# Transposed query, key and maxima rows moved within SBUF without a DRAM buffer, and a reordered last slot

**Trace summary.** How to read it: one execution, slowest core, us unless ns; L and a number is a source line. 1 busy time by engine, 2 the same in 40 slices (tenths; PEclk the granted TensorE clock), 3 DMA queues, 4 the chain that set the end, 5 groups by cost and what they waited for, 6 DMA issues and landing times.

```text
span 2480.4 us, 52415 instructions
## 1 busy us (share of the span) xinstructions
PE 1943.3 (78%) x16390; PEld 1247.7 (50%) x16391; DVE 1708.2 (69%) x4514; ACT 1356.6 (55%) x2969; POOL 1328.3 (54%) x1808
## 2 busy tenths in 40 slices
PE   3678778787877569996588888888888888888453
PEld 1455555555555359996244444444444444444232
DVE  3567777777777432221689999889999999997222
ACT  1245554455555334443377777777777777776311
POOL 1145555555555521112247777777767777665645
PEclk6799998889999879998599999999999999999766
DMA  6122322222222123442222222222222222221143
GB/s 188 50 75 67 84 83 65 81 70 84 66 83 80 48 92 123 121 127 76 51 56 75 80 71 69 74 76 79 68 69 78 75 79 64 60 70 44 49 146 115
DMA packets 172250, 199.26 MB, mean 80 GB/s; under 512 B 32158, under 2 KB 135918, under 8 KB 172016
## 3 DMA queue, kind: packets, MB, share of 16 engines
q1 hardware_dynamic: 157680, 165.87, 23.8%
q0 software_dynamic: 14336, 30.50, 4.0%
HBM read 120.11 MB, written 79.27 MB: 80 GB/s over the span
## 4 chain that ended last, share of the span: by engine, by line
PE 36%; DVE 18%; DMA 14%; issue 12%; ACT 7%; SPq 7%; POOL 6%; ACTq 0%; POOLq 0%; DVEq 0%
DVE MX L1345 8%; PE CS L838 5%; PE OB L855 5%; PE CS L1027 5%; PE AB L816 5%; PE AB L1015 4%; DMA max_dram<-MTS 3%; DMA QS<-max_dram 3%; SPq L480 3%; DMA parts_dram<-PARTS 3%; ACT PT L702 3%; DMA QS<-parts_dram 2%; PE AB L820 2%; SPq L475 2%; POOL QK L1638 2%
## 5 line engine op out<-in xcount | busy, mean ns | idle before, releaser
L1345 DVE TENSOR_REDUCE MX<-AB 128x2 f32<-128x512 f32 (+1 forms) x1408 | 925.5, 680 | 193.2 <-PE AB L816 90.9
L702 ACT ACTIVATE PT<-CS 128x512 f32<-128x512 f32 x1408 | 761.4, 603 | 175.1 <-PE CS L838 146.5
L838 PE MATMUL CS<-QS,KM 128*128 128x256 bf16 (+1 forms) x3072 | 528.9, 266 | 9.6 <-DMA QS<-max_dram 3.7
L816 PE MATMUL AB<-KM,QS 96*128 96x512 bf16 x1024 | 385.3, 393 | 52.6 <-DVE MX L1345 19.6
L855 PE MATMUL OB<-PT,VB 128*32 128x256 f32 (+1 forms) x6144 | 387.3, 369 | 0.0
L838 PEld LDWEIGHTS CS<-QS,KM 128*128 128x128 bf16 x3072 | 275.7, 100 | 176.3 <-ACT PT L702 45.1
L855 PEld LDWEIGHTS OB<-PT,VB 128*32 128x32 f32 x6144 | 165.7, 109 | 147.4 <-issue 68.7
L816 PEld LDWEIGHTS AB<-KM,QS 96*128 96x128 bf16 x1024 | 99.5, 97 | 188.6 <-DVE MX L1345 97.8
L1703 POOL DMA_INDIRECT xs<-H,SIDX x128 | 136.0, 1062 | 76.5 <-DVE SIDX L1438 43.2
L1648 POOL TENSOR_TENSOR RMS<-RMS,NHALF 128x32 f32<-128x32 f32 x32 | 174.5, 5452 | 2.7
L1505 DVE TENSOR_TENSOR OT<-CS,KM 128x256 f32<-128x256 f32 x71 | 30.1, 425 | 206.4 <-PE CS L1027 206.4
(11 more groups left out here) (265 smaller groups left out, 3655.6 us busy)
## 6 DMA issues: line engine op xcount, KB each, us to landing
parts_dram<-PARTS SPq DMA_DIRECT2D x192, 128.0 KB
QS<-parts_dram SPq DMA_DIRECT2D x384, 64.0 KB
MB<-mod_dram SPq DMA_DIRECT2D x64, 320.0 KB, 3.4
xs<-KM SPq DMA_DIRECT2D x32, 385.0 KB, 3.3
KU<-parts_dram SPq DMA_DIRECT2D x64, 192.0 KB
KM<-xs SPq DMA_DIRECT2D x71, 128.0 KB, 2.2
ys<-OT SPq DMA_DIRECT2D x71, 128.0 KB, 1.7
KU<-parts_dram SPq DMA_DIRECT2D x64, 128.0 KB
```

The costliest lines, as they stand in the source:

```text
L702: nc.scalar.activation(PT[:, (2 * G + kb) % 4, g0 * w:g1 * w], CS[n % 3][:, :], ACT.Exp).then_inc(e_exp.sem, 1)
L816: mm(bank[:, :].rearrange("p (j t) -> p j t", j=2), QS[0:ROWS, o, c, q * P:q * P + P], KM[0:ROWS, o, j:j + 2, c, :], start=True, stop=True ...
L838: x = mm(CS[n % 3][:, g * w:g * w + w], KM[:, o, j, c, kb * P:kb * P + P], QS[:, o, c, T - w:T], start=(g == 0), stop=bool(L), skip_group_ ...
L1345: v.tensor_reduce(dst, src, AX.X, ALU.max).then_inc(e_amax.sem, 1)
```

**Old kernel.**

- Time, median of 3 runs: 2488.13 us (2488.03 to 2491.45)
- Profiled execution: 2482.36 us, span 2480.4 us
- Busy, share of the span: PE 78%, DVE 69%, ACT 55%, POOL 54%
- Chain that ended last: PE 36%, DVE 18%, DMA 14%, issue 12%, ACT 7%, SPq 7%
- of it, by DMA: max_dram<-MTS 3%, QS<-max_dram 3%, parts_dram<-PARTS 3%, QS<-parts_dram 2%
- Mean granted TensorE clock: 0.919

**Reference program.**

```python
x = L0_attn_x                                    # 32 batches, 256 tokens, 128 features
for L in (0, 1):
    sa, ca, ga, sb, cb, gb = modulation(L)       # per batch
    h = layernorm(x) * (1 + ca) + sa
    q, k, v = h @ Wq.T, h @ Wk.T, h @ Wv.T       # L0: biases and rotary turn; 16 heads of 8
    # L0: causal softmax attention. L1: 32 score heads of 4, two for each value head:
    #     (softmax(s1) - lam * softmax(s2)) @ v, then an RMS norm per head
    x = x + ga * (attention(q, k, v) @ Wo.T)
    h = layernorm(x) * (1 + cb) + sb
    x = x + gb * experts(h)                      # L0: top 2 of 8; L1: top 1 of 8 with a capacity
return x
```

**Modification.** Split parts go from PARTS straight to KU and QS, one transfer for each of six terms and each of the two, and each part's as soon as that part is written; the turned maxima go from MTS straight to QS. In the last slot the last value products stand ahead of the turn of the negated maxima, and their evacuation ahead of the copy to MTS. In the second layer two masked copies instead of three stand ahead of the negated maxima; in the first layer the two copies stand ahead of the second part of the routing's index arithmetic.

```diff
--- before.py
+++ after.py
@@ -237,8 +237,6 @@
         TURN = [MI, OB, AB[0], AB[1]]
         XB, HB, YB = [MI, OB], [AB[0], AB[1], AB[2], CS[0]], [CS[1], CS[2]]
 
-        parts_dram = nc.dram_tensor("parts_dram", [BUFS, 2, 3, P, T], BF16, kind="Internal").ap()
-        max_dram = nc.dram_tensor("max_dram", [BUFS, 64, T], BF16, kind="Internal").ap()
         xs0 = nc.dram_tensor("xs0", [NEXP * REGION, D], F32, kind="Internal").ap()
         ys0 = nc.dram_tensor("ys0", [TILES0 * FT, D], F32, kind="Internal").ap()
         xs1 = nc.dram_tensor("xs1", [NEXP * CAP, RW], F32, kind="Internal").ap()
@@ -250,12 +248,12 @@
         e_qkps, e_cos, e_qkrot, e_sin, e_qk = (event("e_qkps"), event("e_cos", 2, 0), event("e_qkrot", 1, 0),
                                                event("e_sin", 2, 0), event("e_qk"))
         e_split = event("e_split", 4)
-        e_pout, e_qs, e_ku = event("e_pout", 3, by=16), event("e_qs", 6, by=16), event("e_ku", 3, by=16)
+        e_qs, e_ku = event("e_qs", NT, by=16), event("e_ku", NT, by=16)
         e_km = event("e_km", 2, 4)
         e_vps, e_v = event("e_vps"), event("e_v")
         e_amm, e_amax = event("e_amm", *AUNITS), event("e_amax", *AUNITS)
         e_nm, e_nmT, e_mts = event("e_nm", 3), event("e_nmT"), event("e_mts")
-        e_mout, e_min = event("e_mout", by=16), event("e_min", by=16)
+        e_min = event("e_min", by=16)
         e_cmm, e_exp = event("e_cmm", 12, 32), event("e_exp", 12, 32)
         e_pv, e_ot = event("e_pv", *GROUPS), event("e_ot", 2, 4)
         e_otT, e_tok = event("e_otT", 2, 4), event("e_tok", 2, 4)
@@ -433,12 +431,9 @@
                         n = 2 * J * NC8
                         wait(sp, e_mts, L, i, own=w_sp)
                         wait(sp, e_min, L, i - 3)
-                        sp.dma_start(max_dram[ph, 0:n, :], MTS[0:n, :]).then_inc(e_mout.sem, 16)
-                        wait(sp, e_mout, L, i, own=w_sp)
                         wait(sp, e_cmm, L, i - 3, own=w_sp)
                         sp.dma_start(QS[ROWS:ROWS + 2 * J, ph, :, :].rearrange("p c t -> p (c t)"),
-                                     max_dram[ph, 0:n, :].rearrange("(r c) t -> r (c t)", c=NC8)
-                                     ).then_inc(e_min.sem, 16)
+                                     MTS[0:n, :]).then_inc(e_min.sem, 16)
                     if s4:
 
                         b = i - 1
@@ -460,26 +455,19 @@
                         keep_x(i - 2)
                     if s1:
                         b, o = i + 2, (ph + 2) % 3
-                        wait(sp, e_split, L, b)
-                        wait(sp, e_qs, L, b - 3)
-                        wait(sp, e_ku, L, b - 3, own=w_sp)
-                        for part in range(3):
-                            sp.dma_start(parts_dram[o, :, part].rearrange("q p t -> p q t"),
-                                         PARTS[:, part, :].rearrange("p (q t) -> p q t", q=2)
-                                         ).then_inc(e_pout.sem, 16)
-                        wait(sp, e_pout, L, b, own=w_sp)
-
-                        wait(sp, e_km, L, b - 1, own=w_sp)
-                        for t0, n in ((0, 3), (3, 2), (5, 1)):
-                            src = parts_dram[o, 1, TERMS_K[t0]:TERMS_K[t0] + n]
-                            sp.dma_start(KU[PAIR * t0:PAIR * (t0 + n), :, :].rearrange("p c t -> p (c t)"),
-                                         src.rearrange("a (r c) t -> (a r) (c t)", c=NC8)).then_inc(e_ku.sem, 16)
                         wait(sp, e_cmm, L, b - 3)
                         wait(sp, e_amm, L, b - 3, own=w_sp)
-                        for t in range(NT):
-                            sp.dma_start(QS[PAIR * t:PAIR * (t + 1), o, :, :].rearrange("p c t -> p (c t)"),
-                                         parts_dram[o, 0, TERMS_Q[t]].rearrange("(r c) t -> r (c t)", c=NC8)
-                                         ).then_inc(e_qs.sem, 16)
+                        wait(sp, e_km, L, b - 1, own=w_sp)
+                        for part in range(3):
+                            wait(sp, e_split, L, b, (1, 3, 4)[part])
+                            for t in range(NT):
+                                if TERMS_K[t] == part:
+                                    sp.dma_start(KU[PAIR * t:PAIR * (t + 1), :, :].rearrange("p c t -> p (c t)"),
+                                                 PARTS[:, part, T:2 * T]).then_inc(e_ku.sem, 16)
+                            for t in range(NT):
+                                if TERMS_Q[t] == part:
+                                    sp.dma_start(QS[PAIR * t:PAIR * (t + 1), o, :, :].rearrange("p c t -> p (c t)"),
+                                                 PARTS[:, part, 0:T]).then_inc(e_qs.sem, 16)
 
                 def load_gb(b):
 
@@ -607,6 +595,8 @@
                             if s == 0:
                                 tok(i - 1, 1)
                         G = group_of(L, s) if s3 else None
+                        if s3 and s == SLOTS - 1:
+                            evac(i, GROUPS[L] // 2 - 1)
                         if L == 0:
                             chores(i, ph, s)
                         if G is not None:
@@ -619,8 +609,6 @@
                             numerators(i, G, 1)
                             if G >= 2 and G % 2 == 0:
                                 evac(i, G // 2 - 1)
-                    if s3:
-                        evac(i, GROUPS[L] // 2 - 1)
                 def chores(i, ph, s):
 
                     s1, s2, s3, s4, s5, s6 = stages(i)
@@ -667,7 +655,8 @@
                     if s1 and s == 4 - L:
 
                         wait(act, e_qk, L, i + 2)
-                        wait(act, e_pout, L, i + 1)
+                        wait(act, e_qs, L, i + 1)
+                        wait(act, e_ku, L, i + 1)
                         nc.scalar.activation(PARTS[:, 0, :], QK[:, :], ACT.Copy).then_inc(e_split.sem, 1)
                     if s == 1 and L == 1 and (not isinstance(i, int) or i + 3 < NB):
                         weigh(i + 3)
@@ -684,7 +673,7 @@
                         nc.scalar.activation(PARTS[:, 1, :], RES[:, :], ACT.Copy).then_inc(e_split.sem, 1)
                     if s2 and s == 9:
                         wait(act, e_nmT, L, i + 1)
-                        wait(act, e_mout, L, i)
+                        wait(act, e_min, L, i)
                         n = 2 * HEADS[L] * NC8
                         nc.scalar.activation(MTS[0:n, :], MIB[0:n, 0:T], ACT.Copy).then_inc(e_mts.sem, 1)
 
@@ -883,6 +872,10 @@
 
                     pending = None
                     for s in range(SLOTS):
+                        if s == SLOTS - 1 and pending is not None:
+                            values(i, ph, pending, 0)
+                            values(i, ph, pending, 1)
+                            pending = None
                         if s4 and s < GROUPS[L] // 4:
                             turn_out(2 * s)
                         G = group_of(L, s) if s3 else None
@@ -980,7 +973,7 @@
                             scores(i, ph, G, 2)
                         for u in units[1:2]:
                             max_unit(i + 1, (ph + 1) % 3, u)
-                        drain = pending is not None and (G is not None or s == SLOTS - 1)
+                        drain = pending is not None and G is not None
                         if G is not None and L:
                             scores(i, ph, G, 3)
                         for u in units[2:]:
@@ -1314,12 +1307,13 @@
                         v.tensor_tensor(YG[:, :, :], MI[:, 0:T].rearrange("p (q d) -> p q d", q=QB),
                                         MB[:, 0, :].unsqueeze(1).to_broadcast([P, QB, D]), ALU.mult
                                         ).then_inc(e_yg.sem, 1)
-                    if s5 and (s, k) == (9, 1):
+                    if s5 and (s, k) == (9, 2):
                         place(i - 2, 1)
-                    if s1 and (s, k) in (((9, 2), (9, 3)) if L == 0 else ((7, 3), (8, 1), (8, 3), (9, 0))):
+                    masked = [(7, 1), (7, 3), (9, 0), (9, 1)] if L else [(9, 0), (9, 1)]
+                    if s1 and (s, k) in masked:
 
                         b, o = i + 2, (ph + 2) % 3
-                        j = [(7, 3), (8, 1), (8, 3), (9, 0)].index((s, k)) if L else k - 2
+                        j = masked.index((s, k))
                         if j == 0:
                             wait(dve, e_ku, L, b)
                             wait(dve, e_cmm, L, b - 3)
```

**Estimate beforehand.** Ends of dependent chains were taken to set the first layer, VectorE's 3 us idle per step to bound the second's gain. Terms of 64 and 26 us make 90; 2488 less 90 is 2398 us, range 2350 to 2450.

**After the run.** The edit saved 3.8% of the run time.

The changed kernel takes 2395.49 us (median of 4 runs, 2390.09 to 2399.14) against 2489.79 us for the kernel before on the same chip: ratio 0.9618, 95% interval 0.9595 to 0.9641, 94 us less. The forecast was 2398 us.

A forecast was written before the change was run, and what follows sets the result against it.

The forecast's parts named there:

- 64 us forecast for the first layer: First layer: direct split parts and earlier landing of the maxima save 2.0 us per step, 64 us over 32 steps.
- 26 us for the second: Second layer: one maxima leg and one masked copy leave the path, 0.8 us per step, 26 us over 32 steps.
- 1.6 us per step: First layer: TensorE's wait for the reloads, 33.8 us in 21 steps, is given back by the direct transfers.
- a fixed load: First layer: masked copies still have to follow the negated maxima, so only 0.4 us per step was counted there.
- only two transfers remain to be issued behind the last split part: First layer: the last part is in place 3 to 4 us after the split, 4 us earlier than before.
- 0.4 us per step: First layer: share counted of TensorE's 1.6 us per step idle for negated maxima, through value products in front and earlier maxima.
- the strongest way to a slower kernel: Both layers: value products and evacuation in front delay the maxima 0.5 us net in 64 steps; 2520 us; slower, chance 0.08.
- the saved leg: Turned maxima, second layer: they travel 1.76 us out and 1.89 us back on the chain; one leg goes.
- The bound: Second layer: VectorE is busy 31.57 of a 34.53 us step, so only about 3 us per step can be had.

**Why the prediction was right on the time and wrong on the layers.**

**The time.** The kernel was forecast at 2398 us, range 2350 to 2450, with a chance of 0.88 for faster; it took 2395.49 us. The sum came out by luck, because two errors cancelled: 64 us forecast for the first layer against 41.8 measured, 26 us for the second against 45.7.

**The main cause.** The round trips through DRAM were on the path that ended last, and taking them out, together with placing the masked key copies right behind the negated maxima, makes the gain. With only the split parts sent through DRAM again the kernel took 2445.81 us, 50 us more; with only the masked copies in their old places 2437.40 us, 42 more; with only the turned maxima through DRAM 2429.45 us, 34 more; with only the old order of the last slot 2378.57 us, 17 less. In the second layer the four differences sum to 44.4 us, near the 45.7 us gained. In the first they sum to 81.5 us where it gained 41.8, as the parts depend on each other there: the score products of the next step start when the masked copies are done, and those need both the keys and their turn on VectorE.

The clock is a smaller cause that no run separates. In the second layer the mean granted clock was 1.00 before and after. In the first (300 to 800 us) it rose from 0.92 to 0.95, and a TensorE matmul took 107 instead of 110 ns on average (416.61 us for 3891 and 405.38 us for 3675). By an estimate from these rows, 3% of TensorE's 81% of 746.5 us, that is at most 18 of the first layer's 41.8 us, if all of TensorE's work were on the path.

**The steps that failed in the first layer.** The forecast put 1.6 us per step, 51 of its 64 us, on the direct parts, by TensorE's wait for the reloaded query rows. But another wait ended almost as late. The same score products need the masked copies, and in the kernel before these ended only 0.44 us ahead of the products (mean of 29 steps). So the direct parts alone, added to the old kernel, gave 24.9 us in the first layer, 0.8 us per step, and took it to 2460.41 us, 28 us less than 2488.17. The masked copies were a fixed load to the forecast, and they were the next limit.

The forecast also said that only two transfers remain to be issued behind the last split part, so that it is in place 3 to 4 us after the split. Two do belong to that part, but more are left when it is ready. SyncE issues twelve transfers, one every 0.64 us, and of this train of 7.7 us three to five had begun when the last part was complete. In one step the last part began to be written at 506.83 us and took 0.69 us, while its key transfer was issued only at 511.39 and released the copies at 513.95, 6.4 us behind the split; the median of 32 steps is 6.9 us. VectorE waited 22.5 us in 21 steps for it. With the same twelve transfers and the keys ahead of the queries the kernel took 2357.77 us, and the first layer 674.9 us instead of 704.7. That is 71.6 us under the old kernel's 746.5, more than the term of 64 us, but the 71.6 us hold the new place of the masked copies too, which the forecast did not price. What the direct path alone holds with the keys first, no run shows.

The Trainium skill, "DMA: Bandwidth & Descriptors", section "Issuing engines are not separate DMA queues", says that the sequencer's time to start a DMA is usually small beside the DMA. The trace agrees for one transfer (0.60 us against 2.41 us to land) and not for the train, which at 7.7 us is three times one landing.

**The reordered last slot.** The forecast counted on it for part of 0.4 us per step in the first layer, and named as the strongest way to a slower kernel that the value products and the evacuation in front delay the maxima by 0.5 us net in each of 64 steps. With the value products and their evacuation in their old places, and all else changed, the kernel took 2378.57 us: 17 us faster, by 10.1 us in the first layer and 5.9 in the second. TensorE's wait for the negated maxima did halve, from 33.4 to 17.7 us in 21 and 22 steps. But behind it TensorE waits for bank MI until MTS is copied (10.2 us in 22 steps), which the value products had covered before, and the next step starts with VectorE's copies anyway.

The named delay is there in the second layer alone: the copy to MTS starts 2.48 us behind the negation against 1.65 us in the old order (medians), 0.8 us later. The next step's maxima start only 0.14 us later for it, and the saved leg outweighs it. In the first layer the MTS copy starts 1.52 us behind the negation in either order, so the delay can't make the 10.1 us. They stand ahead of the next step's score products, where TensorE is idle 22.1 us from 300 to 780 us against 14.8 us in the old order; by an estimate from these 21 steps that is 11 us in 31. What makes the products later there is open.

**The term of the second layer was too small.** It was put at 0.8 us per step and came to 1.47. The bound, VectorE's 3 us of idle time per step, held: 1.8 us are left. Undoing one part at a time splits the 45.7 us: 26.7 for the maxima's way, 16.6 for the old places of the masked copies, one more of which stood ahead of the negation, 7.0 for the parts, and 5.9 less for the reordering, 44.4 in all. The forecast named the first two causes and priced them together at 26 us, where undoing them costs 43.3.

**The masked copies in the first layer** were treated by the forecast as a fixed load behind the negated maxima. Their move ahead of the index arithmetic is worth 29.7 us there. With the old places they start 2.71 us behind the negation and with the new ones 2.15 us (means of 29 steps), 1.07 us of which is the wait for the keys; with the keys issued first it is 0.94 us. The 0.56 us between 2.71 and 2.15 make 17 us over 31 steps, and the other 12 us are not explained.

**What to carry to other kernels.**

When a store and a reload are replaced by direct transfers in more and smaller pieces, count the issues: number times issue time is a train on one engine, and what is wanted first must be issued first. A transfer that lands sooner pays in full only if its consumer is also next in its engine's order: here the direct parts gave 28 us alone and 50 us with the copies moved. Before a wait is taken for the gain, look for the input that ends next behind it. Work moved into a wait can cost time if it covered another wait where it stood; here it cost 17 us.

**What the runs showed of the hardware that was not expected.**

Issuing a direct transfer of 64 KB from PARTS to KU or QS held SyncE 0.60 us in the median, a reload of 64 KB from the DRAM buffer to QS 0.42 us; single issues took up to 2.18 us, and in one step three took 3.26 us together instead of 1.84. The landing hardly changed: 2.41 us for a direct transfer on the chain and 2.47 us for a reload before. So a direct transfer saves the other leg and not part of its own. For the turned maxima it may even be the slower leg: the direct transfer of 32 KB took 2.30 and 2.40 us the two times that it stands on a chain (with the masked copies in their old places and with the parts through DRAM, both at the start of the second layer), the reload of the same rows 1.89 us on the chain of the kernel before. The Trainium skill, "DMA: Bandwidth & Descriptors", section "Anatomy of one DMA — SWDGE (gpsimd) path", puts the fixed cost of a DMA issued by GpSimd at about 2 us, most of it the receipt of the last write and not the moving of bytes. These transfers are SyncE's, and a cost that hardly hangs on the bytes agrees with the trace: the store of 128 KB took 1.99 us and that of 32 KB 1.76 us. How much of it is the receipt no run here shows.
